# Score products of two 32-row groups issued together, alternating, in a two-layer attention and FFN kernel

### What is the reference?

```python
qp = q @ Wq.T
k, v = jnp.split(latent_kv @ Wkv_expand.T, 2, axis=-1)
# 16 heads of 16 features
scores = jnp.einsum('bhqd,bhkd->bhqk', qh, kh) * inv_sqrt_d
scores = jnp.where(causal, scores, jnp.finfo(scores.dtype).min)
attn = jax.nn.softmax(scores, axis=-1)
out = jnp.einsum('bhqk,bhkd->bhqd', attn, vh)
return out.transpose(0, 2, 1, 3).reshape(b, sq, H) @ Wout.T
```

### Which lines change?

The scores of steps k and k+1 (k even) are now issued in the turn of step k, and the odd turn issues none. Both masks come first; then the products alternate between the two steps, and so between two groups of 32 rows and two banks. The wait on the exponentials, for the reuse of the banks, goes from f - 3 to f - 2 for the pair. Each step still gives its own signal. No other engine's program changes.

```diff
+        ROWS3 = 2
...
-                wait(pe, s3_exp, f - 3)
-                mm(bank(w), identb[:], mask[:].rearrange("p k l -> p (k l)"), start=True, stop=False)
-                r = slice(32 * w, 32 * w + 32)
+                if k % ROWS3 != 0:
+                    return
+                wait(pe, s3_exp, f + ROWS3 - 4)
+                for v in range(w, w + ROWS3):
+                    mm(bank(v), identb[:], mask[:].rearrange("p k l -> p (k l)"), start=True, stop=False)
                 t = slice(b * P, (b + 1) * P)
                 for ct in range(DC):
                     for e in range(2):
                         o = 2 * ct + e
-                        last = mm(bank(w)[:, o * P:(o + 1) * P], q3[r, k // 8, e, ct, t], k3[r, k // 8, ct, t],
-                                  start=False, stop=(o == 3))
-                last.then_inc(s3_mm, 1)
+                        for v in range(w, w + ROWS3):
+                            r = slice(32 * v, 32 * v + 32)
+                            last = mm(bank(v)[:, o * P:(o + 1) * P], q3[r, k // 8, e, ct, t], k3[r, k // 8, ct, t],
+                                      start=False, stop=(o == 3))
+                            if o == 3:
+                                last.then_inc(s3_mm, 1)
```

### What does the profiler show before the change?

How to read it: one execution, slowest core, us unless ns; L and a number is a source line. 1 busy time by engine, 2 the same in 40 slices (tenths; PEclk the granted TensorE clock), 3 DMA queues, 4 the chain that set the end, 5 groups by cost and what they waited for, 6 DMA issues and landing times.

```text
span 1091.5 us, 21391 instructions
## 1 busy us (share of the span) xinstructions
PE 1006.2 (92%) x7492; PEld 840.4 (77%) x7492; DVE 712.1 (65%) x1438; ACT 453.7 (42%) x1365; POOL 395.2 (36%) x446
## 2 busy tenths in 40 slices
PE   3999999999999999977878999987999999987997
PEld 3888888888888888866767888875777777765885
DVE  5577676767676767647996334342357777787984
ACT  2544343434343434344413443433334544443552
POOL 3165454545454545427734342530000000101331
PEclk9999999999999999997888999996579999998997
DMA  9210000000000000002020000000000000000000
GB/s 376 90 81 2 1 1 0 0 0 0 0 0 0 0 0 0 0 1 70 13 53 1 1 0 0 0 0 1 1 1 2 1 0 0 0 1 1 20 19 39
DMA packets 5384, 21.14 MB, mean 19 GB/s; under 512 B 1848, under 2 KB 2112, under 8 KB 4384
## 3 DMA queue, kind: packets, MB, share of 16 engines
q1 hardware_dynamic: 4224, 18.51, 4.5%
q0 software_dynamic: 544, 1.44, 0.5%
q10 hardware_dynamic: 576, 0.66, 0.2%
HBM read 18.51 MB, written 2.10 MB: 19 GB/s over the span
## 4 chain that ended last, share of the span: by engine, by line
PE 60%; issue 16%; DVE 12%; POOL 5%; ACT 4%; DMA 1%; ACTq 0%; POOLq 0%; DVEq 0%
PE ps L452 7%; PE ps L748 6%; PE ps L454 5%; PE ps L453 5%; PE ps L587 5%; POOL hT_lo L1767 4%; PE ps L522 4%; PE ps L539 3%; PE ps L761 3%; PE ps L568 2%; PE ps L776 2%; DVE arena L1258 2%; PE ps L553 2%; PE ps L826 1%; PE ps L742 1%
## 5 line engine op out<-in xcount | busy, mean ns | idle before, releaser
L1686 POOL TENSOR_TENSOR arena<-arena 96x256 f32<-96x256 f32 x256 | 208.9, 835 | 214.7 <-DVE arena L1258 214.6
L943 ACT ACTIVATE arena<-ps,arena 128x128 f32<-128x128 f32 x256 | 90.4, 365 | 198.6 <-DVE arena L1268 190.8
L1257 DVE TENSOR_TENSOR arena<-ps,rope_c 96x512 f32<-96x512 f32 x128 | 87.8, 686 | 128.3 <-PE ps L454 128.2
L452 PE MATMUL ps<-xn_lo,wc_hi 128*96 (+1 forms) x512 | 154.1, 301 | 1.0 <-ACTq L316 0.9
L919 ACT ACTIVATE arena<-ps 128x256 f32<-128x256 f32 (+2 forms) x260 | 110.0, 479 | 106.1 <-PE ps L553 44.7
L454 PE MATMUL ps<-xn_hi,wc_hi 128*96 (+1 forms) x512 | 143.4, 280 | 0.0
L453 PE MATMUL ps<-xn_hi,wc_lo 128*96 (+1 forms) x512 | 143.0, 279 | 0.0
L1767 POOL TENSOR_TENSOR hT_lo<-arena,hT_hi 128x512 fp32r<-128x512 f32 x64 | 83.7, 1330 | 111.4 <-ACT hT_hi L1054 111.3
L1112 ACT ACTIVATE late<-ps,arena 128x128 f32<-128x128 f32 x256 | 73.0, 368 | 103.9 <-DVE arena L1484 103.9
L452 PEld LDWEIGHTS ps<-xn_lo,wc_hi 128*96 128x96 f32 x512 | 82.3, 161 | 29.0 <-issue 18.5
L1384 DVE SCALAR_TENSOR_TENSOR x<-ps,arena,x 128x256 f32 (+1 forms) x128 | 53.1, 477 | 73.1 <-PE ps L454 73.0
(11 more groups left out here) (206 smaller groups left out, 2244.1 us busy)
## 6 DMA issues: line engine op xcount, KB each, us to landing
arena<-in_L_ffn_fc_w SPq DMA_DIRECT2D x2, 2048.0 KB, 9.9
x<-in_x SPq DMA_DIRECT2D x2, 1024.0 KB, 7.5
arena<-in_L_xattn_Wq SPq DMA_DIRECT2D x2, 1024.0 KB, 12.5
arena<-in_L_xattn_Wo SPq DMA_DIRECT2D x1, 2048.0 KB, 22.9
out_x<-x SPq DMA_DIRECT2D x4, 512.0 KB, 2.6
arena<-in_L_xattn_w_kc_q SPq DMA_DIRECT2D x2, 768.0 KB, 14.0
arena<-in_L_xattn_W_qr SPq DMA_DIRECT2D x1, 768.0 KB, 17.0
arena<-in_L_ffn_w_down SPq DMA_DIRECT2D x1, 704.0 KB, 4.0
```

Of the source, the lines that this page charges most:

```text
L452: mm(o, w_hi, m_lo, start=start, stop=False)
L943: last = nc.scalar.activation(prob[:, p % 4, k, :], bank(SB + k // 2)[:, (k % 2) * P:(k % 2 + 1) * P], ACT.Exp, bias=nmax[:, p % 2, k:k + ...
L1257: V.tensor_tensor(t1[:, h, :], q, rc, ALU.mult)
L1686: last = G.tensor_tensor(roped[:, p % 2, h, lo:lo + GT], t1[:, h, lo:lo + GT], t2[:, h, other:other + GT], ALU.add)
```

### What were the times without the change?

| | |
|---|---|
| time, median of 3 runs | 1093.22 us (1086.74 to 1093.3) |
| span of the profiled execution | 1091.5 us |
| TensorE busy over the span | 1006.2 us (92%) |
| VectorE busy over the span | 712.1 us (65%) |
| chain that ended last, TensorE's share | 60% |
| score products (L748), first and last start | 761.7 us, 975.1 us |
| row maximum (L1484), one | 0.69 us |
| copy of the transposes (L1495), one | 0.69 us |
| four exponentials (L1112), one step | 1.14 us |

### What was expected?

TensorE was taken to bound the kernel where the change acts. Saving 27.5 us on score products, less 6 to 7 us given back, left about 20 us net: 1073 us predicted, between 1062 and 1087.

### Faster or slower?

Change in run time: -1.7%.

The changed kernel takes 1073.2 us (median of 4 runs, 1072.57 to 1074.1), against 1090.38 us (1086.74 to 1093.3) for the kernel before on the same chip; the ratio is 0.9833, 95% interval 0.9805 to 0.9861. Two of the four runs of the kernel before took about 1087 us; in the fourteen runs of it beside the experiments it took 1090.8 to 1095.9 us, so against those the change is worth 19 to 20 us.

A forecast was written before the change was run, and what follows sets the result against it.

The forecast's parts named there:

- A step saves 0.43 us, 64 steps save 27.5 us: Score products, alternating two groups of 32 rows: a step falls from 1.08 to the first block's 0.65 us.
- 6 to 7 us are given back in the odd turn, waiting for VectorE's copy of bank 4: Transposes of odd turns without an output projection: some 0.4 us of waiting each, for half of 32 pairs.
- VectorE comes near to its own limit: In the shorter turn VectorE, 77% busy before, comes near its limit; no time was set for it.
- In the early stretch a step may save more: Where the granted clock is only 0.57, a step may save more than 0.43 us; no size given.
- Groups of 32 rows overlap hardly at all, 1106 us: Opposite case: little overlap, and TensorE waits 0.4 us for VectorE in 32 odd turns; slower by over 1%: chance 0.06.

### Why was the prediction right?

The prediction was 1073 us, and 1073.2 us was measured. Its mechanism was right, but it took both the saving and what is given back too small and left out a gain of the clock. These cancel, so that the number came out to the microsecond is luck.

- *The main cause.* Products that read different groups of 32 rows run beside each other on TensorE. With the two steps alternating, sixteen matmul records, the products of two steps, take 1.09 us, where the eight of one step took 1.08 us; the same order and banks with both steps on one group of rows takes 1.98 us, and in that one run the third block is as long as before the change (229.6 against 230.1 us). With the pair kept and each step's products issued in a row, the sixteen take 1.64 us and the kernel 1084.47 us, against 1073.2 us with the alternation. So about half of the gain in time needs the alternation, and all of it the different rows. The Trainium skill states of weight loads, in "TensorE: Matmul & The Clock Gate", Part 3 ("What overlaps and what doesn't"), that they overlap running products only where the row group differs. The 1.09 and 1.98 us agree; the 1.64 us shows that strict alternation is not needed for some of it.
- *A step saves 0.43 us, 64 steps save 27.5 us*: too small. It was taken from 0.65 us for the first block's products, which alternate between groups of 64 rows. Groups of 32 rows saved 0.535 us a step, 34 us in all.
- *6 to 7 us are given back in the odd turn, waiting for VectorE's copy of bank 4*: that wait is there, and in total it was sized about right; it went from 1.3 to 7.4 us, though in 12 places of up to 2.1 us and not in 16 of 0.4. But it was not the largest. The prediction missed the wait of a sequence's first mixing for ScalarE's copy of the mixed values, which went from 3.9 to 11.8 us. The copy stood behind the exponentials of the odd step, they behind its row maximum, and that behind VectorE's residual add and statistics. With that copy put ahead of the exponentials the changed kernel took 1063.5 us, 9.7 us less; the kernel before gained 4.0 us by the same move. So some 6 to 8 us of what TensorE had saved were lost at this place (9.7 less 4.0 by the times, 11.8 less 3.9 by the waits).
- *VectorE comes near to its own limit*: it rose from 77% to 82% busy, but it doesn't set the pace. With 0.40 us less of its work in every turn, the steady turn (the last 47 of the block) went from 2.94 to 2.86 us only, and the time fell by 6.3 us.
- *In the early stretch a step may save more*: nothing stood in the sum for it. The products of a step did save more at half the clock, 0.97 us, but the first four turns got only 0.7 us shorter, as TensorE waited 3.6 us more for VectorE's part in preparing the next block's weights. The first 16 turns together got 11.9 us shorter, and up to 8 us of that are the granted clock: 0.94 instead of 0.67 between 780 and 810 us. That a higher clock there can be worth this much fits the kernel before with VectorE's copy cut: its steady turn is unchanged (3.12 against 3.11 us), its clock there is 1.00, and it is 11 us faster. Why the clock comes up sooner with less work in a turn wasn't tried and stays open.
- *Groups of 32 rows overlap hardly at all, 1106 us*: the overlap is nearly whole, 1.09 us for two steps against 1.08 us for one. With it taken away, by one group of rows for both steps, the kernel took 1095.51 us.

The sum as it came out, in the two profiles: 11.9 us in the first 16 turns, 0.17 us in each of the 47 after them (8 us), 1.6 us lost at the block's end and 1.5 us won in the next block make about 20 us, of 34 us that the products alone lost at the full clock. Set beside the prediction: the saving was 7 us larger than it said, up to 8 us came from the clock, and what was given back is then, as an estimate, 34 + 8 - 20 = 22 us where it had 6 to 7.

### What carries over to other kernels?

Where small products read few rows of the array, put products of different row groups next to each other, each into its own bank; two groups of 32 rows cost here what one did (1.09 against 1.08 us). Then follow what the faster engine runs into: not the busiest other engine, but the one place where its next instruction waits on a chain through fixed orders. Here putting one copy of 0.61 us ahead of the exponentials on ScalarE won 9.7 us, and taking 0.40 us of VectorE's work out of every turn 6.3 us. And when a time is compared across a stretch of low granted clock, look at that stretch by itself, since the clock may explain more of it than the change.

### What did the runs show that was not expected?

Products of two row groups overlap also when one step's are issued wholly before the other's: 1.64 us for sixteen records against 1.98 us on one group. And the granted clock, between its levels of 1.2 and 2.4 GHz, moved with small changes elsewhere. In the first four turns of the block it was 0.50 of full in the kernel before, though TensorE was never idle there (17.81 of 17.81 us). From 780 to 810 us its mean was 0.67 in the kernel before, where TensorE was busy 29.24 of 30 us, and 1.00 with VectorE's copy cut, where it was busy 28.74 us.

In the steady stretch the clock fell in the changed kernel, behind waits of no more than 1.35 us, and stayed at 1.00 with ScalarE's copy moved, although single waits there reach 1.45 us and TensorE's busy time was nearly the same (113.2 and 113.8 of 125 us from 815 to 940 us). So neither the longest wait nor the busy time tells in these runs when it falls; the cause stays open. In the changed kernel the fall itself cost little, some 0.3 us in a sequence of four turns; with VectorE's copy cut, where a turn is shorter, it cost 0.9 us. Two such sequences of the changed kernel, and then two with the copy cut (windows of TensorE alone, from a row maximum to the fourth after it):

```profile
840.96:852.70 11.74, 10.47 (x114) 1.00 0.00 0
864.55:876.60 12.05, 11.31 (x110) 0.86 0.00 0
```

```profile
842.09:853.07 10.98, 10.06 (x112) 1.00 0.00 0
864.76:876.63 11.87, 11.29 (x108) 0.86 0.00 0
```
